# One sum of squares for two layer norms in a row, and the doubling of a residual's last rows put ahead of the first norm

**Profile.** One profiled execution on the slowest core, in us unless ns is written; L12 is line 12 of the kernel. 1 busy time (PEld: TensorE's weight loads), 2 busy tenths in 40 slices (PEclk: granted clock), 3 DMA queues, 4 the chain that ended last, 5 costly groups with the idle time before them and its releaser, 6 DMA issues. The chain is left out here.

```text
span 408.7 us, 8904 instructions; the slowest of 8 cores (398.4 to 408.7 us)
## 1 busy us (share of the span) xinstructions
PE 372.9 (91%) x3554; PEld 292.2 (72%) x3582; DVE 195.6 (48%) x663; ACT 158.1 (39%) x436; POOL 70.6 (17%) x118
## 2 busy tenths in 40 slices
PE   6898798888888999999999999999999999998995
PEld 3676566666764886778677867887778677876895
DVE  2051132171012954496449644955486449554641
ACT  1435411322543632264226423632264226422750
POOL 0000001930003410042004200420042004200340
PEclk9999995995998989999999999989999999899999
DMA  7999596000002240235022402240225022000000
GB/s 189 328 319 337 176 280 243 1 2 0 2 0 92 90 176 2 55 127 178 2 73 109 176 2 87 95 176 2 58 124 178 2 68 114 2 2 0 2 2 14
DMA packets 5769, 39.72 MB, mean 97 GB/s; under 512 B 736, under 2 KB 1376, under 8 KB 3680
## 3 DMA queue, kind: packets, MB, share of 16 engines
q1 hardware_dynamic: 5728, 39.15, 28.1%
HBM read 39.02 MB, written 0.13 MB: 96 GB/s over the span
## 5 line engine op out<-in xcount | busy, mean ns | idle before, releaser
L91 PE MATMUL psum<-zeros 128*128 128x512 bf16 (+1 forms) x360 | 100.8, 396 | 4.7 <-POOL zeros L219 1.3
L91 PEld LDWEIGHTS psum<-zeros 128*128 128x128 bf16 x388 | 38.6, 102 | 31.5 <-issue 7.8
L1084 POOL TENSOR_TENSOR squared<-kk 128x260 f32<-128x260 f32 x6 | 3.7, 621 | 132.4 <-ACT kk L1438 132.4
L1042 ACT ACTIVATE squared<-centred 128x130 f32<-128x130 f32 x24 | 6.1, 303 | 40.9 <-DVE centred L1027 40.9
L1498 ACT ACTIVATE mix_rectified<-psum 128x130 f32<-128x130 f32 x36 | 9.0, 280 | 21.2 <-PE psum L1281 21.2
L1286 PE MATMUL psum<-mix_hidden,late_weights 128*128 128x130 f32 x144 | 17.1, 275 | 0.0
L1286 PEld LDWEIGHTS psum<-mix_hidden,late_weights 128*128 128x128 f32 x144 | 16.6, 191 | 0.0
L1277 PE MATMUL psum<-xx,late_weights 128*128 128x130 f32 x72 | 11.6, 284 | 3.5 <-DVE xx L1417 3.5
L1421 DVE TENSOR_TENSOR mix_hidden<-mix_rectified 128x130 f32<-128x130 f32 x36 | 9.3, 295 | 11.0 <-ACT mix_rectified L1498 11.0
L148 ACT ACT_TABLE_LOAD x7 | 9.0, 1283 | 14.4 <-PEq L428 4.6
L1277 PEld LDWEIGHTS psum<-xx,late_weights 128*128 128x128 f32 x72 | 9.4, 190 | 6.5 <-DVE xx L1417 6.5
(11 more groups left out here) (414 smaller groups left out, 947.5 us busy)
## 6 DMA issues: line engine op xcount, KB each, us to landing
late_weights<-late_dram SPq DMA_DIRECT2D x6, 1797.0 KB, 7.6
early_weights<-early_dram SPq DMA_DIRECT2D x6, 1744.5 KB, 7.8
tok_weights_then_experts<-experts_dram SPq DMA_DIRECT2D x1, 5388.0 KB, 23.0
ffn_weights<-ffn_dram SPq DMA_DIRECT2D x1, 2757.0 KB, 31.6
tok_weights_then_experts<-tok_dram SPq DMA_DIRECT2D x1, 2304.0 KB, 20.4
tok_weights_then_experts<-tok_dram SPq DMA_DIRECT2D x1, 1536.0 KB, 10.8
relu_weights<-relu_dram SPq DMA_DIRECT2D x1, 1059.0 KB, 24.0
moe_weights<-moe_dram SPq DMA_DIRECT2D x1, 931.0 KB, 37.3
```

The costliest lines, as they stand in the source:

```text
L91: pe.matmul(psum[:, bank, 0:columns], zeros[:, 0:128], zeros[:, 0:columns], start=True, stop=True)
L1042: act.activation(sq[:, m], xc[:, m], ACT.Square).then_inc(sm[p + "_squared"], 1)
```

**Starting point.**

| what | value |
|---|---|
| median of 3 runs | 412.04 us (409.46 to 412.23) |
| profiled execution, span of the slowest core (6) | 408.7 us |
| profiled execution's own time | not recorded apart from the span |
| spans of the 8 cores | 398.4 to 408.7 us |
| busy: PE, weight load, DVE, ACT, POOL | 91%, 72%, 48%, 39%, 17% |
| of PE's 372.9 us busy, matmuls of zeros (L91) | 100.8 us |
| mean granted clock of TensorE, core 6 | 0.949 |

**Computes.**

```python
def _layernorm(x, axis=-1, eps=1e-05):
    m = jnp.mean(x, axis=axis, keepdims=True)
    v = jnp.var(x, axis=axis, keepdims=True)
    return (x - m) / jnp.sqrt(v + eps)

h = tok(x)                                   # patches, one attention and MLP
h = concat([cls_tok, h], axis=1)
h = h + _L0_attn_ref(_layernorm(h))
h = h + _L0_ffn_ref(_layernorm(h), ...)      # first step inside: _ln(x, n1_g, n1_b), then
                                             # x = x + attention; x = x + MLP(_ln(x, ...))
h = h + _L1_attn_ref(_layernorm(h), ...)     # six layers, the first step of each:
                                             # layer_norm(x, ln1_w, ln1_b), then
                                             # x = x + time_mix; x = x + channel_mix
h = h + _L1_ffn_ref(_layernorm(h), ...)      # mixture of experts
```

**Patch.** The variance of a normed value is v / (v + e), so the root of both norms together is 1 / sqrt(v (1 + e) + e²), and comes from the same sum of squares as the first root, 1 / sqrt(v + e). `two_roots` makes both on ScalarE, one after the other. In the feed-forward block the second norm's mean, subtraction, squares and variance are gone: VectorE first multiplies by the root of both norms (for the affine step), then by the first root (z, the residual). Ahead of the layers, the last rows of H are doubled first, the subtractions and squares are done by halves, both roots are made, and x is scaled; layer 0 takes the centred values and the root of both norms as given, and TensorE runs seven matmuls of zeros in place of its n1 sums.

```diff
+        def two_roots(act, sm, p, var, both_norms, first_norm):
+            act.wait_ge(sm[p + "_var"], 1)
+            for n, (root, scale, e) in enumerate(((both_norms, 1.0 + 1e-5, 4), (first_norm, 1.0, 0))):
+                act.activation(root, var, ACT.Ln, scale=scale, bias=eps[:, e:e + 1]).then_inc(sm[p + "_log"], 1)
+                act.wait_ge(sm[p + "_log"], n + 1)
+                act.activation(root, root, ACT.Exp, scale=-0.5).then_inc(sm[p + "_rstd"], 1)
...
 # feed-forward block, TensorE
                     norm_tensor(pe, sm, "n1", stream(H), stream(sq), stat)
-                    pe.wait_ge(sm["n1_scaled"], S)
-                    norm_tensor(pe, sm, "n2", stream(z), stream(sq), stat)
...
-                        pe.wait_ge(sm["n2_affine"], s + 1)
+                        pe.wait_ge(sm["n1_affine"], s + 1)
...
 # feed-forward block, VectorE
-                    norm_vector(dve, sm, "n1", stream(H), stream(xc), stat, lambda s: rstd[:, s], stream(z))
-                    dve.wait_ge(sm["n1_scaled"], S)
-                    norm_vector(dve, sm, "n2", stream(z), stream(xc), stat, lambda s: rstd[:, s], stream(xc))
+                    norm_vector(dve, sm, "n1", stream(H), stream(xc), stat, lambda s: rstd[:, s], stream(hn))
+                    dve.wait_ge(sm["n1_rstd"], 2)
+                    dve.tensor_tensor(z[:, :, 0], xc[:, :, 0], spread(first_root[:, :], 1, 2), ALU.mult).then_inc(sm["z_made"], 1)
...
 # feed-forward block, ScalarE
-                    norm_scalar(act, sm, "n1", stream(xc), stream(sq), stat, lambda s: rstd[:, s])
-                    norm_scalar(act, sm, "n2", stream(xc), stream(sq), stat, lambda s: rstd[:, s], load=False)
+                    act.preload_act_table_set("natural_log_exp_and_others")
+                    act.wait_ge(sm["n1_centred"], 1)
+                    act.activation(sq[:, :, 0], xc[:, :, 0], ACT.Square).then_inc(sm["n1_squared"], 1)
+                    two_roots(act, sm, "n1", stat(0), rstd[:, 0], first_root[:, :])
                     act.wait_ge(loaded["ffn"], 32)
-                    affine_scalar(act, sm, "n2", stream(xc), stream(hn), vec[:, :, 0], vec[:, :, 1])
+                    affine_scalar(act, sm, "n1", stream(hn), stream(hn), vec[:, :, 0], vec[:, :, 1])
...
 # the block ahead of the layers, TensorE
-                        norm_tensor(pe, sm, "n0", stream(H), as_stream(sq), stat, short=3, long=5)
-                        pe.wait_ge(sm["n0_scaled"], 1)
-                        pe.matmul(bank_of(0), const("double")[0:64], x[0:64, 1], start=True, stop=True).then_inc(sm["doubled"], 1)
+                        pe.matmul(bank_of(0), const("double")[0:64], H[0:64, 1, 0], start=True, stop=True).then_inc(sm["n0_made"], 1)
+                        pe.matmul(bank_of(1), avg[:, :], H[:, 0, 0], start=True, stop=False)
+                        pe.matmul(bank_of(1), avg1[:, :], H[:, 1, 0], start=False, stop=True).then_inc(sm["n0_made"], 1)
+                        keep_clock(pe, 7, 3)
+                        for k, w in enumerate((avg, avg1)):
+                            pe.wait_ge(sm["n0_squared"], k + 1)
+                            last = pe.matmul(bank_of(6), w, sq[:, k], start=(k == 0), stop=(k == 1))
+                        last.then_inc(sm["n0_var"], 1)
+                        keep_clock(pe, 7, 5)
...
 # the same block, VectorE
-                        norm_vector(dve, sm, "n0", stream(H), as_stream(xc), stat, lambda s: rstd[:, 0], as_stream(x))
-                        dve.wait_ge(sm["doubled"], 1)
-                        dve.tensor_copy(x[:, 1], bank_of(0)).then_inc(sm["x_ready"], 1)
+                        dve.wait_ge(sm["n0_made"], 1)
+                        dve.tensor_copy(x[:, 1], bank_of(0)).then_inc(sm["doubled"], 1)
+                        dve.wait_ge(sm["n0_made"], 2)
+                        dve.tensor_tensor(xc[:, 0], H[:, 0, 0], bank_of(1), ALU.subtract).then_inc(sm["n0_centred"], 1)
+                        dve.wait_ge(sm["doubled"], 1)
+                        dve.tensor_tensor(xc[:, 1], x[:, 1], bank_of(1), ALU.subtract).then_inc(sm["n0_centred"], 1)
+                        dve.wait_ge(sm["n0_centred"], 2)
+                        dve.wait_ge(sm["n0_rstd"], 2)
+                        dve.tensor_tensor(x[:, :], xc[:, :], spread(rstd[:, 1], 1, 2), ALU.mult).then_inc(sm["x_ready"], 1)
...
 # layer 0: TensorE, VectorE, ScalarE
-                        norm_sums(pe, at, "n1", N1_MEAN, N1_VAR, 4, 11, "x_new" if layer else None, -2)
+                        if layer:
+                            norm_sums(pe, at, "n1", N1_MEAN, N1_VAR, 4, 11, "x_new", -2)
+                        else:
+                            keep_clock(pe, 5, 7)
...
-                        norm_features(dve, at, "n1", N1_MEAN, ve("ln1_w"), ve("ln1_b"), "shifted")
+                        norm_features(dve, at, "n1", N1_MEAN, ve("ln1_w"), ve("ln1_b"), "shifted", given=(layer == 0))
...
-                        norm_roots(act, at, "n1", N1_VAR)
+                        if layer:
+                            norm_roots(act, at, "n1", N1_VAR)
```

More of the change, by code:

```diff
@@ L597, in build @@
             rstd = sbuf(ctx, "ffn_rstd", S, C)
+            first_root = sbuf(ctx, "ffn_first_root", C)
             q = sbuf(ctx, "ffn_q", 3, S, C)
@@ L607, in build @@
             merge = sbuf(ctx, "merge", 128)
-            sm, used = semaphores(pool, norm_sems("n1", "n2", "n3") + "merging merged qk_made q_copied k_copied "
+            sm, used = semaphores(pool, norm_sems("n1", "n3") + "z_made merging merged qk_made q_copied k_copied "
                                   "v_made v_copied scores_made max_found shifted exp_done summed inverted transposed "
@@ L757, in _ @@
                 def _(dve):
-                    norm_vector(dve, sm, "n1", stream(H), stream(xc), stat, lambda s: rstd[:, s], stream(z))
-                    dve.wait_ge(sm["n1_scaled"], S)
-                    norm_vector(dve, sm, "n2", stream(z), stream(xc), stat, lambda s: rstd[:, s], stream(xc))
+                    norm_vector(dve, sm, "n1", stream(H), stream(xc), stat, lambda s: rstd[:, s], stream(hn))
+                    dve.wait_ge(sm["n1_rstd"], 2)
+                    dve.tensor_tensor(z[:, :, 0], xc[:, :, 0], spread(first_root[:, :], 1, 2), ALU.mult).then_inc(sm["z_made"], 1)
+                    dve.wait_ge(sm["z_made"], 1)
                     for s in range(S):
@@ L933, in build @@
             with ExitStack() as ctx:
-                sm, used = semaphores(pool, norm_sems("n0") + "cleared doubled x_ready")
+                sm, used = semaphores(pool, "cleared n0_made n0_squared n0_var n0_log n0_rstd n0_centred doubled x_ready")
                 with nc.Block() as block:
@@ L959, in _ @@
+                        dve.wait_ge(sm["n0_centred"], 2)
+                        dve.wait_ge(sm["n0_rstd"], 2)
+                        dve.tensor_tensor(x[:, :], xc[:, :], spread(rstd[:, 1], 1, 2), ALU.mult).then_inc(sm["x_ready"], 1)
                     @block.scalar
                     def _(act):
-                        norm_scalar(act, sm, "n0", as_stream(xc), as_stream(sq), stat, lambda s: rstd[:, 0])
+                        act.preload_act_table_set("natural_log_exp_and_others")
+                        for m in range(2):
+                            act.wait_ge(sm["n0_centred"], m + 1)
+                            act.activation(sq[:, m], xc[:, m], ACT.Square).then_inc(sm["n0_squared"], 1)
@@ L962, in build @@
+                        two_roots(act, sm, "n0", bank_of(6), rstd[:, 0], rstd[:, 1])
                 nc.all_engine_barrier(sems_to_clear=used)
@@ L1002, in build @@
             sm, used = semaphores(pool, " ".join(PER_LAYER))
+            AFTER_FIRST = "n1_mean n1_centred n1_squared n1_var n1_log n1_rstd".split()
             def counted(layer):
-                return lambda name, n: (sm[name], PER_LAYER[name] * layer + n)
+                return lambda name, n: (sm[name], PER_LAYER[name] * (layer - (name in AFTER_FIRST)) + n)
             def norm_sums(pe, at, p, mean, var, a, b, x_ready, before=0):
@@ L1021, in norm_sums, with norm_features @@
                 keep_clock(pe, 5, b)
-            def norm_features(dve, at, p, mean, w, b, shifted):
-                dve.wait_ge(*at(p + "_mean", 1))
+            def norm_features(dve, at, p, mean, w, b, shifted, given=False):
+                if not given:
+                    dve.wait_ge(*at(p + "_mean", 1))
+                    for m in range(2):
+                        dve.tensor_tensor(xc[:, m], x[:, m], bank_of(mean), ALU.subtract).then_inc(sm[p + "_centred"], 1)
+                    dve.wait_ge(*at(p + "_rstd", 1))
                 for m in range(2):
[L1027 to L1030, removed]
+                    if not given:
+                        dve.wait_ge(*at(p + "_centred", m + 1))
                     dve.scalar_tensor_tensor(scaled[:, m], xc[:, m], w[:, m:m + 1], rstd[:, 0], ALU.mult, ALU.mult).then_inc(sm[p + "_scaled"], 1)
@@ L1720, in build @@
```

(4 more changed lines are left out.)

**Effect.** Faster: a run takes 2.9% less time than it did.

| | before | after |
|---|---|---|
| median (range), us | 411.94 (409.46 to 412.23), 4 runs | 399.71 (399.61 to 400.44), 4 runs |
| ratio, 95% interval | | 0.9714 [0.9685, 0.9742] |
| profiled execution, slowest core, us | 408.7 | 397.8 (its own time 399.61) |
| the eight core spans, us | 398.4 to 408.7 | 390.1 to 397.8 |

The kernel is faster by 12.2 us. The prediction said 404.7 us (402.2 to 407.6), a gain of 7.3 us: the direction held, the size did not.

What follows compares the result with a forecast made beforehand. The prediction took chains of dependent norm steps, handed between engines, as the bound where the change acts. Its terms, 3.6 + 0.2 + 4.5 - 1 = 7.3 us gained, gave 404.7 us, range 402.2 to 407.6.

Steps and rivals of the forecast that it cites:

- A dropped norm is worth its latency: Both places changed: norm steps run one after another across engines with nothing else able to start, so latency counts, not busy time.
- Feed-forward block, 3.6 us: Second norm's scale follows the first root directly, 3.9 us gone; the other root delays the affine step some 0.3 us.
- Block ahead of the layers, 0 to 0.3 us: Doubling leaves the tail: 1.30 us there, a 0.43 scale stays; against it second root 0.75 and perhaps 0.1 split subtractions.
- Layer 0, 4.5 us: First scaled feature can start at once when the block starts, at 127.68 instead of 132.16 us: 4.5 us gained.
- One microsecond off, because the projections come earlier into the low clock: Layer 0: TensorE's granted clock was 0.73, so earlier projections fall into the low 1.2 GHz clock; 1 us lost.
- The way to end not faster, a clock left low by the missing matmuls: Feed-forward attention and layer 0: TensorE longer at half clock, 8 us given back, time 412 us; within 1% had 0.08.

**Why the time fell by more than was predicted.**

The main cause of the gain is the latency of two norms, as the prediction argued, and that latency is 7 us of it. A straight line through all core spans against the time that each core spent at half clock (1.2 GHz instead of 2.4) gives the span with no half clock: it fell from 395.5 to 388.3 us, 7.2 us. With the two waits put back as nothing but matmuls of zeros, 4.6 and 3.0 us long, the changed kernel took 409.5 us beside 411.2 of before: the gain is time that was waited, not work that was saved.

What the prediction lacked is the rest, most of which comes from TensorE's clock. A core spent 26.1 us at half clock before and 18.6 after, and by that line each such microsecond cost 0.32 us of span: 2.4 us. The slowest core stood 4.9 us above the mean before and 3.8 after: 1.1 us. Together 7.2 + 2.4 + 1.1 = 10.7 us. These shares are estimates; with a second set of ten runs of the kernel before (24.7 us at half clock, slowest core 5.1 us above the mean) the clock's share is 2.0. The 12.2 us of the medians hold some chance more: the four runs of before beside it had a median of 411.94, the 15 later ones 411.21. With the waits put back, the half clock rose from 18.6 to 22.4 us per core, so about half of what the clock had given went again with the latency.

Step by step:

- **A dropped norm is worth its latency.** Right. With the second norm gone from the feed-forward block alone the kernel took 403.2 us, and with only layer 0's norm gone 405.8, beside 410.7. The spans at no half clock fell by 4.2 and 3.8 us, where stretches at full clock show 4.1 and 3.1.
- **Feed-forward block, 3.6 us (3.9 less 0.3 for the other root).** Too small by half a microsecond: at full clock the way from the first subtraction to VectorE's first copy of k fell from 10.34 to 6.20 us. ScalarE made the second root while VectorE multiplied (the affine step starts 0.53 us behind the start of the multiplication in both kernels), so the 0.3 us were never paid. And in the two cores of before that had the full clock there, the second norm's multiplication took 0.91 us instead of 0.43, beside a long operation of GpSimd; that wait went too.
- **Block ahead of the layers, 0 to 0.3 us.** Right: from the start of H's sum to the end of the last write of x, a core at full clock took 5.94 us before and 5.81 after.
- **Layer 0, 4.5 us.** The pure latency was mis-sized. It was read in core 6, which ran there at a granted clock of 0.73. In core 5, at 1.00, the first scaled feature came 4.06 us behind the last write of x, and 1.11 after the change: undisturbed only 2.9 us go. The other 1.5 us were a fall of the clock in core 6. The rest of layer 0's attention got no shorter in itself: at full clock it took 25.63 to 26.26 us in three cores before, and 25.9 in six of seven after.
- **One microsecond off, because the projections come earlier into the low clock.** This is the step that failed, and its sign was wrong. The low clock was taken for something that stays where it is while the work moves into it; it went with the chain that was removed. Before, five of eight cores fell to half clock between the feed-forward block and layer 0 and took 12.0 to 12.4 us for the stretch instead of 10.9. After, none did, and all took 7.85. The projections came at full clock. Core 6 gained 4.6 us between the blocks, and 0.9 more in the rest of layer 0's attention, where the granted clock rose from 0.94 to 1.00. In place of 1 us lost, the clock gave about 2.4 us, the estimate above for the whole kernel.
- **No term for the clock elsewhere.** The feed-forward attention takes 17.0 to 17.2 us where it mostly has the full clock and 19.2 or more where it has not. The short form was seen in 7 of 16 cores with the second norm gone from the feed-forward block, and in 1 of 32 with it, or a wait of its length, in place. It is only a part of why that half alone was worth 7.5 us and not its 4.1: the time at half clock fell from 24.7 to 23.0 us per core, which is 0.5 us, and the slowest core came from 5.1 to 3.1 us above the mean.
- **No term for the slowest core.** The metric is a maximum over eight cores, which lay 10.3 us apart before. The one of 408.7 us was at half clock for 42 us and the one of 398.4 us for 11: at 0.32 that is 9.9 us, nearly all of it. After, the cores of the profiled execution lay 7.7 us apart.
- **The way to end not faster, a clock left low by the missing matmuls.** It did not happen: over all runs the mean granted clock rose from 0.968 to 0.976.

What stays open is why the attention's clock holds more often when the block is 4 us shorter. A busier TensorE just before does not do it: with 27 matmuls of zeros back to back in place of the norm, none of eight cores had the short form. Nor is it the start alone, counted from the core's own start: first copies of k at 72.87 and 72.94 us were followed by the short and the long form. The falls between the blocks do hang on activity: in the kernel before, seven more matmuls of zeros removed them in all eight cores, but held that stretch up by 0.75 us, and the time did not change (ratio 0.9985, interval 0.9951 to 1.002).

**What to carry to other kernels.**

Where one norm follows another on the same data, take both roots from one sum of squares; the price is one logarithm and one exponential, which here hid behind the first multiplication. Read a latency in a core that had the full clock in that stretch, and price the clock apart, per core, from all eight of them: a wait taken out can take its clock falls with it. When the metric is the slowest core, ask what spreads the cores, not only what the mean does. Fillers that outlast the chain they stand beside cost as much as they give.

**What the runs showed of the hardware that had not been expected.**

VectorE's multiplication that makes z, off the critical path, took 0.43 us in six cores and 3.27 us in two. Timeline of the kernel after, core 6:

```profile
73.12 4.44 POOL L654 TENSOR_SCALAR w_fc_large<-ffn_weights,ffn_own 128x1536 f32<-128x1536 f32 x1
...
73.68 3.27 DVE L767 TENSOR_TENSOR z<-ffn_centred,ffn_first_root 128x260 f32<-128x260 f32 x1 [0.17 <-ACT ffn_first_root L165]
```

And core 7, where it had ended before GpSimd's long operation began:

```profile
69.78 0.43 DVE L767 TENSOR_TENSOR z<-ffn_centred,ffn_first_root 128x260 f32<-128x260 f32 x1 [0.17 <-ACT ffn_first_root L165]
...
70.46 4.18 POOL L654 TENSOR_SCALAR w_fc_large<-ffn_weights,ffn_own 128x1536 f32<-128x1536 f32 x1
```

Started 0.56 us behind GpSimd's operation, the multiplication stood until 76.95, 0.61 us ahead of that operation's recorded end. In the six other cores the two did not overlap. The kernel before had the same wait, on the critical path: the second norm's multiplication in core 4 (and 0) took 0.91 us, and it too ended 0.61 us ahead of GpSimd's end.

```profile
68.68 4.18 POOL L645 TENSOR_SCALAR w_fc_large<-ffn_weights,ffn_own 128x1536 f32<-128x1536 f32 x1
...
71.34 0.91 DVE L144 TENSOR_TENSOR ffn_centred<-ffn_centred,ffn_rstd 128x260 f32<-128x260 f32 x1 [2.00 <-ACT ffn_rstd L156]
```

The first multiplication of core 6 of after had started 0.04 us ahead of GpSimd's operation (73.08 against 73.12): it took its usual 0.43 us, and GpSimd's took 4.44 instead of 4.18. The late z moved VectorE's first copy of k in cores 0 and 6 to 6.86 us behind the first subtraction, against 6.20; but ScalarE's first copy of q in core 6 was 0.46 us late as well (5.24 against 4.78 in core 1), where the granted clock was 0.84, so that the wait itself cost about 0.2 us, an estimate. The Trainium skill, "SBUF — State Buffer", section "Who interferes with whom", says that a VectorE instruction with two SBUF inputs contends with a GpSimd instruction that reads SBUF, and that the order of issue decides which of them is blocked. The trace agrees: behind GpSimd's start the multiplication took 3.27 us, ahead of it 0.43.

Also unexpected: core 5 of the kernel after, its slowest at 397.8 us, took 247.1 us from the residual behind layer 0's attention to the last sum of H, and core 7 241.8. Part of it are falls of the clock; in layer 1, where the granted clock was 1.00, it took 31.8 us for the attention half instead of 30.2, with a single wait of 1.6 us for issue on TensorE that core 7 does not have. What held it is not shown.
